# A graph layer with a mixture of experts: loops written out, x2 in a ring, one-hots on ScalarE

**Profile.** How to read it: one execution, slowest core, us unless ns; L and a number is a source line. 1 busy time by engine, 2 the same in 40 slices (tenths; PEclk the granted TensorE clock), 3 DMA queues, 4 the chain that set the end, 5 groups by cost and what they waited for, 6 DMA issues and landing times. The chain is left out here.

```text
span 1082.5 us, 18606 instructions
## 1 busy us (share of the span) xinstructions
PE 727.8 (67%) x4067; PEld 485.1 (45%) x4068; DVE 690.0 (64%) x1624; ACT 488.1 (45%) x1030; POOL 642.9 (59%) x587
## 2 busy tenths in 40 slices
PE   3943443444444445576665497179999999999995
PEld 2622222222222222333333375147777777777773
DVE  3775876777778767666666477935555555555553
ACT  2534434543554345444544143235554545454552
POOL 7757777777777777777777441224443443344342
PEclk9965555555555555555555598579999999999998
DMA  8876787777877887766676384922222222222210
GB/s 245 269 262 221 240 295 283 238 267 263 290 258 233 293 286 238 248 222 225 219 234 211 114 278 148 357 70 39 36 37 41 37 42 44 40 40 44 39 15 1
DMA packets 80121, 188.41 MB, mean 174 GB/s; under 512 B 14275, under 2 KB 44954, under 8 KB 77782
## 3 DMA queue, kind: packets, MB, share of 16 engines
q1 hardware_dynamic: 45764, 114.00, 29.8%
q0 software_dynamic: 32272, 71.54, 25.3%
q10 hardware_dynamic: 2050, 2.49, 0.8%
HBM read 105.30 MB, written 84.57 MB: 175 GB/s over the span
## 5 line engine op out<-in xcount | busy, mean ns | idle before, releaser
L627 POOL DMA_INDIRECT arena<-h_rows,arena x383 | 419.1, 1094 | 124.2 <-issue 81.4
L1030 DVE SCALAR_TENSOR_TENSOR arena<-arena 128x256 f32<-128x256 f32 x416 | 199.4, 479 | 156.6 <-ACT arena L770 147.4
L770 ACT ACTIVATE arena<-arena 128x256 f32<-128x256 f32 x416 | 192.3, 500 | 205.2 <-DMA arena<-h_rows,arena 203.1
L1449 POOL DMA_INDIRECT xs<-ffn_in,q_tok x56 | 58.5, 1044 | 189.6 <-ACT xs L1532 188.4
L1626 PE MATMUL ps<-arena,xs 128*128 x1344 | 156.2, 273 | 2.3 <-DVE xs L1564 2.3
L1602 PE MATMUL ps<-arena,xs 128*128 x672 | 156.7, 384 | 0.9 <-DVE xs L1545 0.9
L1626 PEld LDWEIGHTS ps<-arena,xs 128*128 128x128 f16 x1344 | 130.3, 98 | 31.9 <-issue 7.6
L1564 DVE SCALAR_TENSOR_TENSOR xs<-ps,sh,xs 128x512 f16<-128x512 f32 x112 | 78.9, 746 | 86.9 <-ACT xs L1525 86.9
L1516 ACT ACTIVATE xs<-xs 128x512 f32<-128x512 f32 x112 | 70.6, 630 | 102.7 <-DVE xs L1555 101.2
L1456 POOL DMA_INDIRECT out_dram<-xs,q_tok x56 | 88.6, 1583 | 33.0 <-ACT xs L1532 17.0
L1290 PE MATMUL ps<-ident,arena 128*128 128x128 f32 x66 | 22.7, 448 | 114.9 <-DVE arena L1016 114.9
(11 more groups left out here) (260 smaller groups left out, 1086.5 us busy)
## 6 DMA issues: line engine op xcount, KB each, us to landing
running_max<-arena SPq DMA_DIRECT2D x104, 512.0 KB
arena<-in_L_ffn_W_dram SPq DMA_DIRECT2D x16, 1024.0 KB, 6.5
w_parts<-arena SPq DMA_DIRECT2D x8, 1024.0 KB
arena<-h_rows,arena POOLq DMA_INDIRECT x383, 3.6
arena<-w_parts SPq DMA_DIRECT2D x5, 1024.0 KB, 7.1
arena<-in_L_ffn_b_dram SPq DMA_DIRECT2D x1, 4096.0 KB, 14.7
early_columns<-arena SPq DMA_DIRECT2D x4, 896.0 KB, 4.6
ffn_in<-arena SPq DMA_DIRECT2D x1, 3300.0 KB, 11.8
```

The costliest lines, as they stand in the source:

```text
L627: pool.indirect_dma_start(gath[:, s, :], None, h_dram, bass.IndirectOffsetOnAxis(index, 0), bounds_check=last_h, oob_is_err=False)\
L770: act.activation(run[:, k, s, :], gath[:, s, :], ACT.Copy, scale=col(w_e, g * G + s)).then_inc(s_scaled, 1)
L1030: dve.scalar_tensor_tensor(out=run[:, k, s, :], in0=before, scalar=col(flag, g * G + s), in1=run[:, k, s, :], op0=ALU.add, op1=ALU.max).th ...
```

**Old kernel.**

| what | before |
|---|---|
| median of 3 runs | 1084.57 us (1082.95 to 1085.04) |
| the profiled execution | 1084.26 us, its span 1082.5 us |
| busy of the span: TensorE, VectorE, ScalarE, GpSimd | 727.8, 690.0, 488.1, 642.9 us |
| gather issues of the edge stage (L627), 383 | 419.1 us busy, mean 1094 ns |
| 1 MB loads of W2 parts (5), issue to landing | 7.1 us (median) |
| store of x2, 3.3 MB | 11.8 us |
| load of b1 to all partitions, 4 MB | 14.7 us |

**Task.**

```python
x = x + gnn(layernorm(x), edge_weight1, src, dst, ...)
x = x + ffn(layernorm(x)[None], ...)[0]

def gnn(feat, weight, src, dst, ...):
    h = relu(feat @ W_pool.T + b_pool)
    m = h[src] * weight
    neigh = segment_max(m, dst)              # 0 where a node has no edge
    return feat @ W_self.T + b_self + (neigh @ W_neigh.T + b_neigh)

def ffn(xf, ...):
    top_w, top_i = top_k(xf @ Wg + bg, 2)
    w = softmax(top_w)                       # w_dense: [tokens, 8]
    for e in range(8):
        h = gelu(xf @ W1[e] + b1[e])
        out = out + w_dense[:, e:e+1] * (h @ W2[e] + b2[e])
```

**Change tried.** It does the following. In the edge stage the loops of SyncE, ScalarE, VectorE and TensorE are written out (GpSimd's stay). In the neighbour stage VectorE's five operations are interleaved between two tiles, TensorE and ScalarE take x2 one tile later, x2 goes into a ring of four tiles, each stored on its own as it is made, the routing weights (8 columns) are stored by themselves, and b1 is loaded per expert, five of the eight loads during the stage. In the queue building |iota - slot| of the tokens' second rows is made by ScalarE, one activation a tile, in place of a bulk subtraction on GpSimd and a bulk absolute value on ScalarE. The token buffers lie at another place and are cleared before the barrier.

```diff
 def groups(eng, body):
-    for it in turns(eng, NEXP):
+    for it in range(NEXP):
         body(it, BOTH)
     body(NEXP, REST)
-    with eng.Fori(NEXP + 1, GROUPS // 2 - 1) as it:
+    for it in range(NEXP + 1, GROUPS // 2 - 1):
         body(it, NONE)
     body(GROUPS // 2 - 1, END)
...
 # SyncE, neighbour stage
+B1_DURING = tuple(range(5, NT, 4))
+    if n in B1_DURING:
+        load_b1(B1_DURING.index(n))
+    if n:
+        keep_x2(n - 1)
+keep_x2(NT - 1)
+for e in range(len(B1_DURING), NEXP):
+    load_b1(e)
 sp.wait_ge(s_wd, 1)
-sp.dma_start(x2_v, x2_all).then_inc(s_x2s, 16)
+sp.dma_start(x2_v[:, :, D:XW], cand).then_inc(s_wds, 16)
 sp.wait_ge(s_hf, 1)
+sp.wait_ge(s_wds, 16)
 sp.dma_start(w2_p[:, EARLY:NEXP - LATE], ...)
-sp.wait_ge(s_x2s, 16)
-sp.dma_start(b1_s..., b1...partition_broadcast(P)).then_inc(s_w, 16)
+for r in range(XR):
+    sp.wait_ge(s_x2s[r], 16 * len(range(r, NT, XR)))
...
 # GpSimd, queue building
-pool.wait_ge(s_hf, 1)
-for a, b in HALVES:
-    pool.tensor_tensor(distance[:, a:b, :], half_h[:, 0, 1, a:b]..., iota_h[:, :]..., ALU.subtract)
+pool.memset(tg[:, :, :], 0.0).then_inc(s_tok0, 1)
...
 # ScalarE, queue building
 for h, (a, b) in enumerate(HALVES):
-    act.activation(distance[:, a:b, :], distance[:, a:b, :], ACT.Abs)
+    for n in range(a, b):
+        last = act.activation(oh_row[:, 1, n, :], iota_h[:, :], ACT.Abs, scale=-1.0,
+                              bias=low_second[:, n:n + 1])
...
-    act.activation(oh_row[:, 1, a:b, :], distance[:, a:b, :], ACT.Relu, scale=-1.0, ...)
+    act.activation(oh_row[:, 1, a:b, :], oh_row[:, 1, a:b, :], ACT.Relu, scale=-1.0, ...)
...
 # VectorE, neighbour stage
 def norm(n):
     dve.wait_ge(s_rstd2, n + 1)
+    if n >= XR:
+        dve.wait_ge(s_x2p, n - XR + 1)
+        dve.wait_ge(s_x2s[n % XR], 16 * (n // XR))
...
 for n in range(NT + 1):
+    if n < NT:
+        add(n)
     if n:
         invert(n - 1)
+    if n < NT:
+        statistics2(n)
+    if n:
         norm(n - 1)
     if n < NT:
-        add(n)
+        join2(n)
...
 # TensorE, neighbour stage
-    if 1 <= n <= NT:
-        turn2(n - 1)
-    if n >= 2:
-        gate(n - 2)
+    if 2 <= n < NT + 2:
+        turn2(n - 2)
+    if n >= 3:
+        gate(n - 3)
```

More of the change, by code:

```diff
@@ L73 @@
 PRE_STORES = ((8, 0, 7), (14, 7, 14), (20, 14, 21), (24, 21, 28), (NT, 28, NPRE))
-HR = 4
+HR, XR = 4, 4
 X_CHUNKS = ((0, 5), (5, 10), (10, 15), (15, 20), (20, NT))
@@ L178, in gnn_moe @@
         at[0] = B1_AT
-        x2_all = carve([NT, XW])
-        at[0] = B1_AT
         vrow = carve([D])
@@ L194, in gnn_moe @@
         x2T = carve([2, KD, P])
+        x2_ring = carve([XR, D])
         st2 = carve([NT, 6])
@@ L215, in gnn_moe @@
         half_h = carve([2, 2, NT], F16)
+        low_second = carve([NT])
         code_h = carve([NT + 1], F16)
@@ L398, in gnn_moe @@
         s_x2 = sem("x2_ready")
-        s_x2p, s_x2T, s_x2s = sem("x2_transposed"), sem("x2T_ready"), sem("x2_stored")
+        s_x2p, s_x2T, s_x2s = sem("x2_transposed"), sem("x2T_ready"), sems("x2_stored", XR)
         s_gu = sem("gate_product")
@@ L404, in gnn_moe @@
         s_hf, s_or = sem("slot_halves_ready"), sem("second_row_one_hots_ready")
-        s_ds, s_da = sem("row_distances_ready"), sem("row_distances_absolute")
+        s_da, s_tok0 = sem("row_distances_ready"), sem("token_buffers_cleared")
         s_z, s_oq, s_qd = sem("queue_constants_ready"), sem("queue_one_hots_ready"), sem("queues_complete")
-        s_w = sem("expert_inputs_loaded")
+        s_w, s_wds = sem("expert_inputs_loaded"), sem("dense_weights_stored")
         qr = [0]
@@ L417, in gnn_moe @@
         oh_row = xs_flat[:, 0:ROWS].bitcast(F16).rearrange("p (c t j) -> p c t j", c=2, t=NT)
-        distance = xs_flat[:, ROWS + NT * MOE_TILES:ROWS + NT * MOE_TILES + ROWS // 2].bitcast(F16)\
-            .rearrange("p (t j) -> p t j", t=NT)
+        TG_AT = ROWS + NT * MOE_TILES + 8
+        tg = xs_flat[:, TG_AT:TG_AT + RING * XW].rearrange("p (u d) -> p u d", d=XW)
         oh_col = xs_flat[:, ROWS:ROWS + NT * MOE_TILES].bitcast(F16).rearrange("p (c t j) -> p c t j", c=2, t=NT)
         W2_EVERY = 4
-        W_LOADS = EARLY + 3
+        W_LOADS = EARLY + 2 + NEXP
+        B1_DURING = tuple(range(5, NT, 4))
         TG, TR, TT, TQ = 2, 3, 1, 0
@@ L462, in chunk_in_work @@
             if weights == BOTH:
-                return not (it is FIRST and k == 0)
+                return not (it == FIRST and k == 0)
             return weights == REST and k == 0
@@ L514, in body @@
                                 load_early(pre_at(g + 2, few), FEW if few else MANY)
-                            if part == PARTS - 1 and weights == BOTH and (k == 0 or it is not LAST):
+                            if part == PARTS - 1 and weights == BOTH and (k == 0 or it < LAST):
                                 load_weights(it + k, 1 - k)
@@ L518, in body @@
                                          run[:, k, part * STEPS:(part + 1) * STEPS, :]).then_inc(s_rst[k], 16)
-                        if weights in (BOTH, REST) and k == 0 and it is not FIRST:
+                        if weights in (BOTH, REST) and k == 0 and it > FIRST:
                             store_w2(it)
@@ L526, in _ @@
                 load_early(0, FEW)
[L527 to L533, removed]
+                groups(sp, body)
                 for k in range(2):
@@ L536, in _, with keep_x2, load_b1 @@
                 sp.wait_ge(s_w2s, 16 * NEXP)
+                def keep_x2(n):
+                    sp.wait_ge(s_x2, n + 1)
+                    sp.dma_start(tile_of(x2_v, n)[:, 0:D], x2_ring[:, n % XR, :]).then_inc(s_x2s[n % XR], 16)
+                def load_b1(e):
+                    sp.dma_start(b1_s[:, e, :], b1[e:e + 1, :].rearrange("e h -> (e h)").partition_broadcast(P))\
+                      .then_inc(s_w, 16)
+                sp.wait_ge(s_js, 16)
                 for n in range(NT):
@@ L550, in _ @@
                           .then_inc(s_w, 16)
+                    if n in B1_DURING:
[5 more added lines that the diff above has]
+                    load_b1(e)
                 sp.wait_ge(s_wd, 1)
-                sp.dma_start(x2_v, x2_all).then_inc(s_x2s, 16)
+                sp.dma_start(x2_v[:, :, D:XW], cand).then_inc(s_wds, 16)
                 sp.wait_ge(s_hf, 1)
+                sp.wait_ge(s_wds, 16)
                 sp.dma_start(w2_p[:, EARLY:NEXP - LATE], w2_split[EARLY:NEXP - LATE].rearrange("e p k -> p e k"))\
                   .then_inc(s_w, 16)
-                sp.wait_ge(s_x2s, 16)
-                sp.dma_start(b1_s.rearrange("p e h -> p (e h)"),
-                             b1.rearrange("e h -> (e h)").partition_broadcast(P)).then_inc(s_w, 16)
+                for r in range(XR):
+                    sp.wait_ge(s_x2s[r], 16 * len(range(r, NT, XR)))
                 sp.wait_ge(s_x1s, 16 * NT)
@@ L662, in _ @@
                           allow_small_or_imprecise_dtypes=True).then_inc(s_z, 1)
-                pool.wait_ge(s_z, 1)
                 pool.wait_ge(s_x1s, 16 * NT)
-                pool.wait_ge(s_hf, 1)
-                for a, b in HALVES:
-                    each = [P, b - a, P]
-                    pool.tensor_tensor(distance[:, a:b, :], half_h[:, 0, 1, a:b].unsqueeze(2).to_broadcast(each),
-                                       iota_h[:, :].unsqueeze(1).to_broadcast(each), ALU.subtract).then_inc(s_ds, 1)
+                pool.memset(tg[:, :, :], 0.0).then_inc(s_tok0, 1)
             @block.scalar
@@ L762, in body @@
                         at, slots = pre_of(it, k, weights)
-                        mine = () if it is FIRST and k == 0 else \
+                        mine = () if it == FIRST and k == 0 else \
                             MANY_SLOTS if weights in (NONE, END) else FEW_SLOTS
@@ L801, in _ @@
                 evac_n(0)
-                for n in range(NT + 1):
-                    if n:
+                for n in range(NT + 2):
+                    if 1 <= n <= NT:
                         deviation(n - 1)
@@ L806, in _ @@
                         evac_n(n + 1)
-                    if n:
-                        evac_x2(n - 1)
+                    if n >= 2:
+                        evac_x2(n - 2)
                 act.wait_ge(s_dif, 1)
                 act.activation(th, th, ACT.Tanh, scale=0.5).then_inc(s_th, 1)
+                act.wait_ge(s_z, 1)
+                act.wait_ge(s_x1s, 16 * NT)
+                act.wait_ge(s_hf, 1)
                 for h, (a, b) in enumerate(HALVES):
-                    act.wait_ge(s_ds, h + 1)
-                    act.activation(distance[:, a:b, :], distance[:, a:b, :], ACT.Abs).then_inc(s_da, 1)
+                    for n in range(a, b):
+                        last = act.activation(oh_row[:, 1, n, :], iota_h[:, :], ACT.Abs, scale=-1.0,
+                                              bias=low_second[:, n:n + 1])
+                    last.then_inc(s_da, 1)
                     act.wait_ge(s_da, h + 1)
```

(22 more changed lines are left out.)

**After the run.** Change in run time: -1.1%.

The changed kernel takes 1071.64 us (median of 4 runs, 1070.83 to 1074.86) against 1084.8 us for the kernel before in the same comparison (1082.95 to 1085.04). The ratio is 0.9888, 95% interval 0.9864 to 0.9912: faster by 1.1%. Later comparisons show how far the kernel before scatters: 27 more executions lie between 1078.0 and 1085.8 us, with medians of 1082.8 and 1082.2 us. So some 2 us of the 13 belong to where the first few fell.

The account below looks back on a forecast made before the run. Limits: GpSimd's gather issues (edge stage), TensorE's busy time and DMA load (neighbour stage), VectorE's comparison on the path (queue building); expert stage unchanged. 1084.6 - 0.5 - 1 - 6.5 = 1076.6 us, range 1065 to 1084.

Parts of the forecast that it names:

- the edge stage: Edge stage: GpSimd's gather issues set the pace, lost time lies inside them; 0 to -2 us, -0.5 in the sum.
- the neighbour stage: Neighbour stage: an addition fills VectorE's 0.36 us square-root wait, against more DMA load; -1 us, between -4 and +7.
- the queue building: Queue building: VectorE's comparison gets back about 5.2 us, clearing token buffers off the path 1.3 us; together -6.5 us.
- The 25 small activations: Queue building: ScalarE's 25 small activations, some 0.25 us each, and two large ones fit in the same ten microseconds.
- The term for the clearing: Before the first token gather: clearing the token buffers, 0.98 us, leaves the path with its 0.3 us gap; -1.3 us.
- The bound on the gain: Neighbour stage: TensorE is already busy 45.59 of 50 us, so at most some 4 us can be won.
- The other half of the step: Neighbour stage: an x2 tile behind a 1 MB load, 7.1 us to landing, comes about when its ring slot is wanted.
- The forecast's way to a slower kernel: Neighbour stage: x2 ring waits, 2 us per weight load, and fuller DMA queues lose 12 us; 1089 us; slower: chance 0.10.

**Why the forecast held in its total, and which of its steps missed.**

The forecast was 1076.6 us (1065 to 1084), 8 us faster; measured were 1071.64 us, 13 us faster beside the kernel before of the same comparison and about 11 beside all 31 of its executions (median 1082.5 us). The total lay in the range, 5 us above what was measured; the largest miss is the edge stage.

**The main cause is the queue building: it gave 6.05 us of the 11 to 13.** The forecast was -6.5 us, from VectorE's comparison going back from 6.94 to 1.74 us once GpSimd no longer subtracts beside it, and from the clearing of the token buffers (0.98 us and a gap of 0.3) leaving the path. The traces show 33.73 us from the logits to the first token gather before and 27.68 us after, -6.05 us, and every other trace of either form agrees within 0.3 us. The pair of comparisons takes 1.62 us, and from the logits to the end of VectorE's one-hots the time fell from 27.96 to 22.72 us, -5.24 us, as forecast. The 25 small activations on ScalarE took 0.30 us each (3.61 and 3.89 us in all), where 0.25 was forecast. ScalarE so ends 0.6 us after VectorE, and TensorE's last product, which waited for VectorE before, waits for ScalarE now:

```profile
699.62 1.40 PE L1400 MATMUL ps<-xs 128*128 128x56 f16 x26 [3.93 <-DVE xs L1203]
```

```profile
690.89 1.37 PE L1422 MATMUL ps<-xs 128*128 128x56 f16 x26 [4.23 <-ACT xs L824]
```

The first row is of the kernel before, the second of the changed one. It costs nothing here, as the product ends at 692.26 us and VectorE's own chain gets to it at 692.54 us. The term for the clearing was oversized: of its 1.3 us the traces show 0.6, as the first token gather comes 1.21 us after VectorE's last queue operation in place of 1.80. Another 0.2 us lie in VectorE's chain between. With the loops put back, so that only queue building and neighbour stage were changed, the kernel was 5.65 us faster (1076.5 against 1082.15). Of the slow pair, the Trainium skill says in "SBUF — State Buffer", section "SBUF: two separate sides", that VectorE and GpSimd share a pair of ports, held by one of them for a whole instruction, among other cases where VectorE's operation has two inputs in SBUF and GpSimd's reads SBUF; the 6.94 us beside GpSimd and 1.62 us without it agree.

**The edge stage was undersized.** The forecast said that the lost time lies inside GpSimd's gather issues, not in waits for the engines whose loops are written out, concluded 0 to -2 us and put -0.5 into its sum. The first half is right: with VectorE's 64 low-part passes given to ScalarE as plain copies, the mean issue fell from 1094 to 1035 ns, 22.8 us in all, and the kernel took 1060.83 us, 22 us less. The conclusion failed. The length of an issue depends on what VectorE does in that moment, so GpSimd's work is not independent of the other engines' loops only because it doesn't wait for them. Before, nine issues took 2.33 us, seven of them 43.1 to 43.5 us apart, once in a turn of the loop, where VectorE runs its passes without a gap; with the passes gone no issue took over 1.30 us. These rows of the kernel before show one:

```profile
391.84 2.33 POOL L627 DMA_INDIRECT arena<-h_rows,arena  x1 [0.30 <-issue]
```

```profile
391.84 0.73 DVE L978 SCALAR_TENSOR_TENSOR arena<-arena,wsc 128x512 f16<-128x512 f32 x1
392.50 0.40 DVE L1024 TENSOR_SCALAR arena<-xs,mean_var,rstd 128x256 f32 x1
392.82 0.47 DVE L1030 SCALAR_TENSOR_TENSOR arena<-arena 128x256 f32<-128x256 f32 x1
393.22 0.13 DVE L952 TENSOR_SCALAR wm<-wm 1x1 f32<-1x1 f32 x1
393.52 0.48 DVE L1030 SCALAR_TENSOR_TENSOR arena<-arena 128x256 f32<-128x256 f32 x1 [0.16 <-DVE arena L1030]
```

VectorE is without a gap until about 393.35 us, and the issue ends 0.8 us after that. The Trainium skill says in "SBUF — State Buffer", section "SBUF: two separate sides", that GpSimd can't write the descriptors of its DMAs while VectorE runs an operation in a two-port mode; no trace shows whether these passes run in one, so the 22.8 us that went with them agree in kind only. The loops alone gave 2.6 us (1080.22 against 1082.79, interval 0.4 to 4.8). Beside the other parts they may give more: with the loops put back into the changed kernel it took 1076.5 us, against 1071.64 as changed, 4.9 us across two comparisons, in scatters too wide to tell the two. Six traces show where it lies: the edge stage took 526.9 to 530.9 us with the loops written out, 533.5 and 534.6 us with loops, and the issues in it 411.7 to 415.5 us against 418.1 and 419.1 us, so nearly all of the gain is inside the issues. It is not the number of the longest ones alone: three took 2.33 us in the changed kernel, eight in the one with the 1 MB loads moved, whose edge stage is the same. Whether all comes from issues and passes meeting otherwise stays open: with the passes gone, writing out the loops gave 2.4 us in the medians (1058.47 against 1060.83, overlapping ranges) and 1.6 us in the traced edge stage, where it was 5.6 us with them. For the rest, the Trainium skill states in "Runtime: NRT & Kernel Launch", section "Instruction fetch mechanics", that a taken branch outside the loaded pages stalls for a fetch; no run here separates that.

**The neighbour stage came out near the forecast in sum, not in its parts.** The forecast was -1 us, from at most 4 us won by the new order against a fuller DMA load. The traced stages took 64.3, 60.5 and 59.6 us (as changed, with the loops put back, with each 1 MB load in quarters), against 59.7 to 63.6 us in the four traces with the stage as before: about nothing.

The bound on the gain was the step that failed. It took TensorE's 45.59 busy of 50 us as a floor, 1.86 us a tile. An undisturbed tile takes 1.70 us in place of 2.045, which as an estimate is worth 0.345 x 25 = 8.6 us. TensorE's busy time was no floor: the same 300 instructions of the stage count 52.25 us busy before and 49.71 us in the run with the loads moved, at no higher clock (0.90 and 0.87).

The other half of the step, that an x2 store behind a 1 MB load comes about when its ring slot is wanted, is what the trace shows. VectorE waits 8.1 us for x2 stores in five waits, each for a store issued right behind a load of 1 MB or 512 KB; in the two longest, 2.90 and 3.10 us, that was a 1 MB load. The rows of one, SyncE's 1 MB load and store, and ten microseconds later VectorE's wait for that store:

```profile
634.15 0.43 SPq L551 DMA_DIRECT2D arena<-w_parts  x1
634.62 0.43 SPq L534 DMA_DIRECT2D ffn_in<-arena  x1
...
644.10 0.41 DVE L1120 TENSOR_SCALAR arena<-xs,arena 128x256 f32<-128x256 f32 x1 [3.10 <-DMA ffn_in<-arena]
```

With the five 1 MB loads moved behind the stage the waits fell to 3.2 us and the kernel took 1066.1 us. With each of them in quarters the waits stayed at 8.7 us and the time at 1071.77 us, the DMA engines at 1.05, and the six waits over 0.4 us are for stores right behind the 512 KB loads of b1, which stayed whole. So the bytes in front of the stores cost some 5 us; whether their amount in a stage with full DMA engines is the whole cause, or also the length of the one load ahead of a store, stays open, as no run cut b1's loads as well.

What the waits cost depended on the clock. In the changed kernel VectorE's wait of 3.10 us goes with a late gather, after which TensorE's product takes 1.91 us in place of 1.03 and the granted clock of ten microseconds is 0.72; three tiles there took 4.40, 3.66 and 3.26 us in place of 1.70. The forecast's way to a slower kernel had the ring's waits and the fuller queues cost 12 us in this stage (1089 us; its terms add to 1089.6); the waits came about, but no trace of the stage is over 4 us longer than that of the kernel before.

The parts measured alone add to 2.6 + 5.65 = 8.2 us, the whole measured 11 to 13. The intervals of the three ratios (0.9956 to 0.9996, 0.9925 to 0.9976, 0.9864 to 0.9912) are wide enough to hold this, and no run settles whether the loops give more beside the other parts.

**What to carry to other kernels.**

When GpSimd's DMA issues set the pace and their mean is above that of an undisturbed one (1094 against 1000 ns here), look at what VectorE runs in the same microseconds: taking 64 of its passes away (in a kernel that leaves out the weights' low parts) was worth 22 us, more than the whole change. A faster compute order in a stage that also carries transfers needs the DMA share beside it: what 0.345 us a tile would give was lost to waits while the stage's DMA share rose from 0.66 to 0.86 on average and to 1.01 in parts, and five of its loads fitted in right behind it at no cost. Look at what stands in the queue right ahead of a transfer that somebody waits for. And with executions 8 us apart, one pair of traces gives the place of a gain, not its size: for the loops one pair said 7.5 us, and another of the same stages would have said 2.6.

**What the runs showed of the hardware that was not expected.**

- The duration of a GpSimd gather issue varies with VectorE's work. In the kernel before 262 of 383 took 1.0 us, 97 took 1.1 to 1.3, 15 took 1.4 to 1.7 and nine 2.33; with the low-part passes gone none took over 1.30 us. Seven of the nine come in seven turns of the loop in a row, one in each.
- A stage with equal instructions took 59.7 to 63.6 us in four executions whose neighbour stage is that of the kernel before, at mean granted clocks of 0.90 to 0.93; two of them at 0.90 took 60.3 and 63.6 us.
- Waits of VectorE for stores can cost more than their own length: 3.10 us of waiting were followed by products at the lower clock, 1.91 in place of 1.03 us. With the loops put back, and with the 1 MB loads in quarters, seven and eight waits of at most 1.95 us came to the same sum (8.6 and 8.7 us); there the granted clock read 1.00 throughout the middle of the stage (625 to 665 us and 618 to 658 us), and the stage took 60.5 and 59.6 us in place of 64.3.
